# Second layer reordered, and values computed in tiles of 128 tokens, sent through DRAM to reach the two partition halves per sequence

**Profiler page.** How to read it: one execution, slowest core, us unless ns; L and a number is a source line. 1 busy time by engine, 2 the same in 40 slices (tenths; PEclk the granted TensorE clock), 3 DMA queues, 4 the chain that set the end, 5 groups by cost and what they waited for, 6 DMA issues and landing times.

```text
span 2049.7 us, 52661 instructions
## 1 busy us (share of the span) xinstructions
PE 1799.9 (88%) x18280; PEld 1649.7 (80%) x18281; DVE 1185.3 (58%) x3308; ACT 883.9 (43%) x1847; POOL 938.3 (46%) x996
## 2 busy tenths in 40 slices
PE   4789999999999998999889898978149999999997
PEld 3679999898989888888878888868138888888885
DVE  5776666576656656656656666654454444554442
ACT  1344554455545545655555565544312222222221
POOL 1444543454345335566676666645433333333333
PEclk8889999999999999999999999988579999999998
DMA  3122111121121111111212111211623333333332
GB/s 139 61 83 70 67 46 46 68 68 47 46 81 45 52 59 46 60 60 65 68 54 68 62 64 59 68 34 58 279 53 51 51 52 50 52 52 52 52 52 32
DMA packets 85551, 131.69 MB, mean 64 GB/s; under 512 B 10752, under 2 KB 67584, under 8 KB 84352
## 3 DMA queue, kind: packets, MB, share of 16 engines
q1 hardware_dynamic: 63680, 89.80, 13.7%
q0 software_dynamic: 19392, 26.69, 7.7%
q10 hardware_dynamic: 2304, 12.58, 1.5%
HBM read 58.93 MB, written 45.98 MB: 51 GB/s over the span
## 4 chain that ended last, share of the span: by engine, by line
PE 68%; issue 7%; POOL 7%; DVE 7%; ACT 6%; DMA 3%; SPq 1%; POOLq 0%; ACTq 0%; DVEq 0%
PE ps L617 28%; PE ps L786 14%; PE ps L806 8%; PE ps L602 8%; PE ps L731 3%; POOL qkr L1505 3%; DMA swapped_qk<-qk 3%; PE ps L794 2%; PE ps L712 2%; PE ps L625 2%; ACT hid_whole L856 2%; POOL xn2T L1481 2%; ACT xn L891 1%; ACT hid L861 1%; PE ps L773 1%
## 5 line engine op out<-in xcount | busy, mean ns | idle before, releaser
L786 PE MATMUL ps<-w_gu,e_inT 128*128 x1200 | 317.2, 413 | 2.1 <-ACT e_inT L977 2.1
L617 PE MATMUL ps<-w_f,hid 128*128 128x256 f32 (+1 forms) x2304 | 293.8, 284 | 10.1 <-ACT hid L861 10.1
L617 PE MATMUL ps<-xn2T,w_f 128*128 128x368 f32 x1536 | 296.4, 345 | 0.1
L617 PEld LDWEIGHTS ps<-w_f,hid 128*128 128x128 f32 (+1 forms) x2304 | 281.0, 184 | 15.8 <-ACT hid L861 15.8
L786 PEld LDWEIGHTS ps<-w_gu,e_inT 128*128 128x128 f32 x1200 | 226.9, 189 | 54.0 <-issue 2.9
L617 PEld LDWEIGHTS ps<-xn2T,w_f 128*128 128x128 f32 x1536 | 263.8, 192 | 5.5 <-ACT resid_xfT L856 0.5
L617 PE MATMUL ps<-xnT,w_att 128*128 128x368 f32 x1152 | 224.7, 350 | 30.6 <-issue 16.6
L1098 DVE TENSOR_TENSOR hid<-hid_whole,hid 128x368 fp32r<-128x368 f32 x256 | 136.7, 538 | 172.6 <-ACT hid_whole L856 172.3
L617 PEld LDWEIGHTS ps<-xnT,w_att 128*128 128x128 f32 x1152 | 209.3, 199 | 33.3 <-issue 20.1
L1405 DVE SCALAR_TENSOR_TENSOR e_hid<-ps,e_gate,e_act 128x512 f32<-128x512 f32 x100 | 75.1, 751 | 239.0 <-PE ps L786 239.0
L1548 POOL DMA_INDIRECT out<-e_out,index x100 | 156.5, 1565 | 120.9 <-ACT e_out L988 88.8
(11 more groups left out here) (185 smaller groups left out, 3209.9 us busy)
## 6 DMA issues: line engine op xcount, KB each, us to landing
swapped_qk<-qk SPq DMA_DIRECT2D x128, 184.0 KB, 2.2
e_in<-expert_rows SPq DMA_DIRECT2D x100, 132.5 KB, 2.1
patches<-in_x SPq DMA_DIRECT2D x16, 736.0 KB, 4.2
w_gu<-in_w_gu ACTq DMA_DIRECT2D x8, 1024.0 KB, 15.0
embedded<-hb SPq DMA_DIRECT2D x16, 256.0 KB, 2.2
between_layers<-x_mid SPq DMA_DIRECT2D x16, 256.0 KB, 2.2
x_in<-between_layers SPq DMA_DIRECT2D x16, 256.0 KB, 2.9
hb<-embedded SPq DMA_DIRECT2D x16, 256.0 KB, 3.1
```

The source lines that it names most:

```text
L617: last = pe.matmul(out, a, b, start=k == c == 0, stop=k == 2 and c == n - 1)
L786: last = pe.matmul(ps[:, 1 + 2 * n + u, :], e_inT[u][:, x, c], w_gu[:, z, bass.ds(e, 1), c, n * EFF:(n + 1) * EFF].rearrange("p a n -> p ( ...
```

**Starting point.**

- time, median of 3 runs: 2040.64 us (2035.76 to 2055.34)
- the profiled execution: time: 2051.54 us
- the profiled execution: span on the core: 2049.7 us
- mean granted clock of TensorE: 0.941
- busy: TensorE products: 1799.9 us (88% of the span)
- busy: VectorE, ScalarE, GpSimd: 1185.3, 883.9, 938.3 us (58%, 43%, 46%)
- the chain that ended last, by engine: TensorE 68%, GpSimd 7%, VectorE 7%, ScalarE 6%, DMA 3%

**Task.**

```python
h = layernorm(patches @ W + b)                        # 5888 tokens x 256
x = layernorm(h)
for i in range(2):
    xn = layer_norm(x)
    q, k = xpos(xn @ wq), xpos(xn @ wk)
    v = xn @ wv
    out = (q @ k.T * decay) @ v                       # per sequence and head
    x = swish(xn @ Wg) * group_norm(out) @ Wo + x
    x = gelu(layer_norm(x) @ ffn_w1) @ ffn_w2 + x
h = h + x
xf = layernorm(layernorm(h)) * ln_gamma + ln_beta
probs = softmax(clip(xf @ router_w.T))                # top 2 of 8 experts
h = layernorm(h) and h once more as the residual, plus the experts' gated outputs
```

**Modification.** The values are computed from tiles of 128, 128 and 112 tokens without padding (18 products instead of 24), leave PSUM as rows, are stored to DRAM and loaded again by sequence halves. `xnT` loses its padded columns. In TensorE's order of the second layer the router's transposes (`xfT`) move behind the output projection and the first feed-forward group, and the logits behind the second feed-forward group; the banks are dealt out anew. VectorE forms the final normalisation's scale between the two sine products instead of behind both, GpSimd its root between the cosine products, and the placing of the rows moves from the end of an iteration to the next one.

```diff
 STAGES = {"embed": (-1, 0, BLOCKS), "load": (-1, BLOCKS, ITEMS), "turn": (-1, 0, ITEMS), "attend": (0, 0, ITEMS), "mix": (1, 0, ITEMS), "feed": (2, 0, ITEMS),
-          "finish": (3, BLOCKS, ITEMS), "route": (3, BLOCKS, ITEMS), "scatter": (4, BLOCKS, ITEMS)}
+          "finish": (3, BLOCKS, ITEMS), "route": (3, BLOCKS, ITEMS), "place": (4, BLOCKS, ITEMS), "scatter": (4, BLOCKS, ITEMS)}
...
-DVE_LINKS = {"embed": 3, "load": 1, "attend": 13, "mix": 1, "feed": 0, "finish": 2, "route": 15}
+DVE_LINKS = {"embed": 3, "load": 1, "attend": 13, "mix": 1, "feed": 0, "finish": 2, "route": 12, "place": 3}
...
-    for c in range(DC):
-        yield "route", ("xfT", c)
     for j in range(3):
         yield "mix", ("wo", j)
     yield "feed", ("ffn1", 0)
+    for c in range(DC):
+        yield "route", ("xfT", c)
+    yield "feed", ("ffn1", 1)
     yield "route", ("logits", 0)
-    yield "feed", ("ffn1", 1)
...
-BANKS = {"q": (0, 1), "k": (2, 3), "embed": (4, 5, 6), "yT": (0, 1), "xn2T": (2, 3), "v": (7, 4), "g": (5, 6), "xfT": (0, 1), "wo": (7, 4, 2),
-         "logits": (3,), "scores": (4, 5, 6, 7), "y": (0, 1), "ffn1": (0, 1, 2, 3, 4, 5, 6, 7), "ffn2": (2, 3, 6), "xnT": (4, 5), "prefix": (7,)}
+BANKS = {"q": (1, 3), "k": (0, 2), "embed": (4, 5, 6), "yT": (1, 3), "xn2T": (0, 2), "v": (4, 7), "g": (5, 6), "wo": (7, 4, 2), "xfT": (1, 3),
+         "logits": (0,), "scores": (4, 5, 6, 7), "y": (0, 2), "ffn1": (0, 2, 1, 3, 4, 5, 6, 7), "ffn2": (1, 3, 6), "xnT": (4, 5), "prefix": (7,)}
...
+    v_d = nc.dram_tensor("values", [2, BLOCK, D], F32).ap()
...
-        xnT = buf("xnT", [P, 2, DC, 8 * HALF], F32R)
+        xnT = buf("xnT", [P, 2, DC, BLOCK], F32R)
...
+        v_rows = buf("v_rows", [P, 3, D])
...
+        v_stored, v_spread = event("v_stored", "attend", 1, 32), event("v_spread", "attend", 1, 32)
...
+                if it.has("attend"):
+                    left(w, ("v", 0))
+                    apart()
+                    left(w, ("v", 1))
+                    apart()
+                    if it.n > 0:
+
+                        w.at(v_spread, 1, back=1)
+                        apart()
+                    here = v_d[it.parity("attend")]
+                    sp.dma_start(here[0:2 * P].rearrange("(j p) d -> p j d", p=P), v_rows[:, 0:2]).then_inc(v_stored.sem, 16)
+                    sp.dma_start(here[2 * P:BLOCK], v_rows[0:ROWS[2], 2]).then_inc(v_stored.sem, 16)
+                    w.next(v_stored)
+                    apart()
+                    for half in range(2):
+                        src = here.rearrange("(a h t) d -> h t a d", h=2, t=SEQ)[half]
+                        sp.dma_start(v[half * HALF:half * HALF + SEQ], src).then_inc(v_spread.sem, 16)
...
-                            groups.append((bk[:, 0:BLOCK], [([w_att[:, k, a, c, m * P:(m + 1) * P] for k in range(2)], [spaced(xnT[:, k, c]) for k in range(2)]) for c in range(DC)], done))
+                            groups.append((bk[:, 0:BLOCK], [([w_att[:, k, a, c, m * P:(m + 1) * P] for k in range(2)], [xnT[:, k, c] for k in range(2)]) for c in range(DC)], done))
...
@@ -675,16 +687,12 @@
                 if it.has("attend"):
                     for half in range(2):
                         bk, done = start(("v", half))
-                        for q in range(2):
-                            pair = 2 * half + q
-                            last = product_of_halves(bk[:, q * D:(q + 1) * D], [([w_att[:, k, 3, c] for k in range(2)], [xnT[:, k, c, pair * P:(pair + 1) * P] for k in range(2)])
-                                                                                for c in range(DC)], swapped=True)
+                        for j in ((0, 1), (2,))[half]:
+                            m = ROWS[j]
+                            last = product_of_halves(bk[0:m, j % 2 * D:j % 2 * D + D], [([w_att[:, k, 3, c] for k in range(2)], [xnT[:, k, c, j * P:j * P + m] for k in range(2)])
+                                                                                       for c in range(DC)], swapped=True)
                         last.then_inc(done, 1)
                     project("g")
-                if it.has("route"):
-                    w.next(xf_ready)
-                    for c in range(DC):
-                        turn(("xfT", c), xf[it.parity("route")], tiles)
                 if it.has("mix"):
                     l = it.layer("mix")
                     w.at(gated, DC)
@@ -694,13 +702,17 @@
                 if it.has("feed"):
                     ffn1(0)
                 if it.has("route"):
+                    w.next(xf_ready)
+                    for c in range(DC):
+                        turn(("xfT", c), xf[it.parity("route")], tiles)
+                if it.has("feed"):
+                    ffn1(1)
+                if it.has("route"):
                     left(w, ("xfT", DC - 1))
                     bk, done = start(("logits", 0))
                     for j in range(3):
                         last = product(bk[:, j * EXPERTS:(j + 1) * EXPERTS], [(xfT[:, c, j * P:(j + 1) * P], w_rt[:, c]) for c in range(DC)])
                     last.then_inc(done, 1)
-                if it.has("feed"):
-                    ffn1(1)
                 if it.has("attend"):
                     w.at(rotated, 4)
                     done = [start(("scores", r))[1] for r in range(4)]
@@ -717,7 +729,7 @@
...
                 if it.has("attend"):
-                    left(w, ("v", 1))
+                    w.next(v_spread)
...
                     w.at(h_normed, 1)
                     normalise(hb, xf[it.parity("finish")], "finish1", 3).then_inc(xf_ready.sem, 1)
                 if it.has("attend"):
-                    for half in range(2):
-                        leave(("v", half), v[:, 2 * half:2 * half + 2].rearrange("p a d -> p (a d)"), cols=512)
+                    if it.n > 0:
+
+                        w.at(v_stored, 1, back=1)
+                    leave(("v", 0), v_rows[:, 0:2].rearrange("p j d -> p (j d)"), cols=512)
+                    leave(("v", 1), v_rows[0:ROWS[2], 2], rows=ROWS[2], cols=D)
                     for c in range(DC):
                         bk, _ = full(w, ("g", c))
                         act.activation(th[:, c], bk[:, 0:BLOCK], ACT.Tanh, scale=0.5).then_inc(tanh_ready.sem, 1)
...
+                gelu(0)
                 if it.has("route"):
                     for c in range(DC):
                         leave(("xfT", c), xfT[:, c, 0:BLOCK], ACT.Identity, scale=fm[:, 6, 0, c:c + 1], bias=fm[:, 6, 1, c:c + 1])
+                gelu(1)
                 if it.has("finish"):
 
                     if it.n - 3 > BLOCKS:
@@ -915,22 +945,8 @@
                     for j, m in enumerate(ROWS):
                         last = act.activation(resid[0:m, j], hb[0:m, j], ACT.Identity, scale=grown[0:m, j:j + 1], bias=sunk[0:m, j:j + 1])
                     last.then_inc(resid_ready.sem, 1)
...
+                gelu(2)
+                gelu(3)
                 leave_y(0)
...
                     measure("finish", hb, "finish1", stats["finish1"])
+                if it.has("place"):
...
-                if it.has("attend"):
-                    for a in range(2):
+                def sine_product(a):
+
+                    if it.has("attend"):
                         w.next(qk_swapped[a])
                         sine = rope[:, a * 2 + 1].unsqueeze(1).broadcast_to([P, 16, SEQ])
                         both = swapped_qk[:, 2 * a:2 * a + 2].rearrange("p c (q t) -> p (c q) t", t=SEQ)
                         dve.tensor_tensor(both, both, sine, ALU.mult).then_inc(sinned_ready.sem, 1)
+
+                sine_product(0)
+                if it.has("finish"):
+                    w.next(roots["finish1"])
+                    if it.n - 3 > BLOCKS:
+
+                        w.at(resid_ready, 1, back=1)
+                    dve.tensor_scalar(grown[:], rstd["finish1"][:, 0:3], 1.0, None, ALU.add)
+                    lower("finish1", 3)
+                    dve.scalar_tensor_tensor(sunk[:], mv["finish1"][:, :, 0], -1.0, rstd["finish1"][:, 0:3], ALU.mult, ALU.mult).then_inc(h_normed.sem, 1)
+                sine_product(1)
                 if it.has("embed"):
...
-                if it.has("finish"):
-                    w.next(roots["finish1"])
-                    if it.n - 3 > BLOCKS:
-
-                        w.at(resid_ready, 1, back=1)
-                    dve.tensor_scalar(grown[:], rstd["finish1"][:, 0:3], 1.0, None, ALU.add)
-                    lower("finish1", 3)
-                    dve.scalar_tensor_tensor(sunk[:], mv["finish1"][:, :, 0], -1.0, rstd["finish1"][:, 0:3], ALU.mult, ALU.mult).then_inc(h_normed.sem, 1)
...
-                if it.has("route"):
-                    place(it, w, link)
...
-                bk, free = full(w, ("prefix", 0))
+                bk, free = full(w, ("prefix", 0), back=1)
...
-                if it.has("scatter"):
-
-                    w.next(scattered)
+                if it.n - 4 > BLOCKS:
+
```

(62 more changed lines are left out.)

**Outcome.** New time over old: 1.0746, so slower.

The changed kernel takes 2198.32 us (median of 4 runs, 2193.66 to 2200.0) against 2044.4 us of the kernel before (4 runs, 2035.76 to 2055.34): the ratio is 1.0746, with a 95% interval of 1.0688 to 1.0804. It is about 154 us slower.

A forecast was written before the change was run, and what follows sets the result against it. TensorE was taken as nearly always busy in the first layer, held by the scores, and in the second held most by the router's transposes; 51 + 12 + 10 - 15, about 58 us gained, gave 1982 us, range 1955 to 2015.

The forecast's parts named there:

- the wait of the router's transposes: Second layer: the transposes' waits for the normalised rows, 51.3 us in 14 blocks, were expected to go.
- shorter value products: Six of 24 value products fewer per block: 0.78 us each, 12 us over 16 second-layer blocks, near 0 in the first layer.
- the clock: Six transposes behind the wait take 1.48 us instead of 0.80; the clock's return should give 10 us in transposes and projection.
- new waits: About 1 us a block for gated rows from GpSimd, and freed time meeting the scores' chain: 15 us back.
- the values' trip through DRAM: Two successive transfers of 2.2 and 2.9 us, with about 14 us free in the second layer: no wait expected there.
- The strongest way to the other side: Trip held up behind ScalarE and in SyncE's queue; weighted sums wait 3 us in 32 blocks, 96 us; about 2080 us.

**Why the prediction was wrong.**

The prediction was 1982 us: 51 us gained from the wait of the router's transposes, 12 us from shorter value products, 10 us from the clock, 15 us lost to new waits, and no cost for the values' trip through DRAM. The time is 2198 us. The step that failed is the price of that trip: its load was put at 2.9 us and took 10.1 us, and what else the trip does to TensorE's program and to SyncE's queue was put at nothing.

**The main cause of the loss is the values' trip through DRAM.** With the whole change except the trip (values computed pair by pair, as before) the kernel takes 2004.7 us; with the trip 2198.3 us. The 194 us have three parts, each shown by a run. They were taken off one after the other, in this order only; in another order their sizes may differ.

- *The load of 46 rows, 87 us.* With each half of the values loaded as 48 rows instead of 46, two of which nothing reads, the time fell to 2110.9 us, because a half lands in 3.1 us where the load of 46 rows took 10.1 us; with 47 rows it takes 17.9 us and the kernel 2452 us. At 46 rows two packets are under way at a time, at 47 one. The Trainium skill's page "DMA: Bandwidth & Descriptors", section "Why a DMA increments its semaphore by 16 and not by 1", states that a transfer is split over the largest number of engines up to 16 that divides the slowest dimension of both sides; by it 46 rows get 2, 47 get 1 and 48 get 16, and these traces agree for 46 and 47 packet by packet, and for 48 by the landing time (10 packets under way in the mean).
- *The place of TensorE's code, some 38 us of the time and over 50 without the cure's own cost.* TensorE's instructions come in packets of 256, and it stands still where a packet is late. Six products fewer are 12 instructions fewer per block of tokens. That moved the borders between these blocks of 256 so that the dense stretch of scores and weighted sums has three of them with 1.7 to 3.5 us of work between, while the packets start 3.0 us apart or more and TensorE goes on 1.15 to 1.8 us after one is in; and it moved the first loop's start to 13 instructions ahead of a border. With 154 increments of a semaphore put ahead of the two loops of TensorE's program, which move the code and do nothing else, the kernel with 48 rows took 2073.3 instead of 2110.9 us; the increments' own price, some 15 us (the step between blocks that holds 104 of them went from 40.6 to 55.4 us), is in that time. The converse shows it without any trip: with 350 increments that put the loops where the changed kernel has them, the kernel with the whole change except the trip takes 2114.2 instead of 2004.7 us, of which the increments themselves are about 45 us. The Trainium skill's page "Runtime: NRT & Kernel Launch", section "Instruction fetch mechanics", has the blocks of 16 KiB, and calls the cost of crossing a border mostly hidden; here the packets have that size, and the cost is not hidden where a border falls into work this dense, so the measurement decides.
- *The order in SyncE's queue, 46 us.* The load of the patches (736 KB) stood behind the trip in SyncE's queue, was issued 2.7 us ahead of the scores instead of 11.4 us, and held up the packets of instructions: stops of up to 5.4 us among the scores. With the patches issued ahead of the trip, in the kernel with 48 rows and the increments, these stops are 2.3 us at most, and 2073.3 went to 2026.9 us. The patches first with TensorE's code left in its place was not run.

What remains, 22 us above 2004.7, is about the price of the increments: the two steps from block to block that hold them are 22 us longer than with the old values, the nine in the first loop 10 us longer together, the nine in the second 5 us shorter. With all three parts mended the trip is thus still no gain over the values computed as before (2026.9 against 2004.7 us). No kernel was run that has the good places of code without paying for them. Why some blocks of the first layer still have stops of 2 us with the patches first is open.

Point by point:

- *The trip costs two transfers of 2.2 and 2.9 us, and about 14 us lie free for it in the second layer, so no wait.* This is the step that failed first. The store was right (2.0 us). The load was priced from the load of a block between the layers, of the same size, but that one had 128 and 112 rows; this one has 46 a half, and took 10.1 us. The time from the end of the value products to the store's issue (1.6 us in the first layer, 3.2 us in the second, while ScalarE copies the values out) was left out. And the free time was read in the second layer alone; in the first it was 10.8 us. Even so the priced load would have been in time: in a block of the first layer the sums stood ready 7 us after its issue. With 10 us they waited up to 6.2 us, 66.3 us in all.
- *The strongest way to the other side: the trip is held up, behind ScalarE and in SyncE's queue, until the weighted sums wait 3 us a block, 2080 us.* It named the right place, and SyncE's order, which it named as a cause, did cost 46 us, though through TensorE's instructions and not through the values. It missed how few packets of the load are under way at a time, and that a stop can halve the clock behind it: after one of 3.2 us the granted clock was 0.50 for some 10 us, which about doubled its price.
- *What the sum did not hold at all:* that the change of a program's length has a price of its own. Nothing in the rows that it drew on showed instructions arriving; the 26 us in which TensorE stood still for no cause that the profile names ("issue") in the kernel before were there to be asked about.
- *The wait of the transposes goes.* Right: 75.1 us in the whole run before, 15.6 us in the changed kernel, in two waits at the end. The whole change except the trip took 41 us off the kernel before; transposes, clock and new waits were forecast at 51 + 10 - 15 = 46 us.
- *Shorter products: 0.78 us a block in the second layer, near 0 in the first.* Right, but masked. They measured 0.74 us (3.12 to 2.38). With the load in 48 rows, the code moved and the patches first, the blocks of the second layer take 40.2 us against 40.8 with the values computed as before, those of the first 42.8 against 41.7. So what gain there is shows in the second layer, and even a trip without any cost would have been worth about 12 us (16 blocks at 0.74 us).

**What to carry to other kernels.**

Before a transfer is priced from another of the same size, compare the number of rows: 46, 47 and 48 rows of the same data took 10.1, 17.9 and 3.1 us here. A change in a long unrolled program of small instructions also moves its code; look where the packets of 256 instructions begin, read the waits "for issue" in both profiles, and test with idle instructions ahead of the loop, counting their own time (45 of 110 us in one run here). And a wait put into a queue that is served in order delays everything behind it, also what seems to have slack: the late transfer can hold up the instructions themselves.

**What the runs showed of the hardware that was not expected.**

- A load in two halves of 184 to 192 KB took 10.1 us with 46 rows a half and 17.9 us with 47, and 3.1 us for one half with 48; a packet of 1 KB takes 46 ns mostly in all three, and it is the number under way at a time that differs (2, 1 and 10).
- TensorE goes on 1.15 to 1.8 us after a packet of 16384 bytes of instructions is in (42 of 43 stops in the kernel with 48 rows). Such packets can be held up by data: a stop of 5.07 us ended with a packet that came in right behind the 736 KB of patches, and with the patches issued earlier the longest stop among the scores was 2.3 us. In the second layer of the same kernel, which has no such load, the stops among scores and sums were 0.27 us at most in the loop.
- A semaphore increment in TensorE's program held it up for 0.14 us (31.07 us for 212, 19.12 us for 138), about as long as a product of 256 columns takes in a row of them (3.12 us for 24).
